# Moving the next group's preparation by two to three units in a fused embedding, selective-scan and quantized-matmul kernel

### What does this kernel compute?

```python
h = lora_down[x] @ lora_up                        # rank 16 -> 1024 channels
u = layernorm(h)
xp = u @ x_proj.T                                 # 32 for dt, 16 for B, 16 for C
dt = softplus(xp[..., :32] @ dt_proj.T + dt_b)
dA = exp(dt[..., None] * A)                       # 16 states per channel
dBx = dt[..., None] * B[:, :, None, :] * u[..., None]
for t in range(128):                              # the scan
    s = dA[t] * s + dBx[t]
    y[t] = (s * C[t]).sum(-1)
h = h + y + D * u
h = h + fp8(layernorm(h)) @ fp8(weight.T) * scales + bias
```

### What was edited?

The tables of places change, and nothing else. The first transposes of the next group's rows move from TensorE's unit 11 to 14, the variance's matmul from 13 to 16, the second transposes from 25 to 28, C from 27 to 30, B from 53 to 54. The jobs of the second, third and fourth channel pair (z, x, u) move by three, three and one units. VectorE's `dt_max`, `u_mul` and variance move with them, its four maxima of the group before by one unit. ScalarE's copies and softplus chains move by one granule (the last softplus and the last `u_out` by none), GpSimd's second split by one granule. The gathers and the first split stay where they are.

```diff
-PE_Z = {2: 1, 16: 2, 30: 3, 44: 4}
-PE_X = {6: 1, 20: 2, 34: 3, 48: 4}
-PE_U = {8: 1, 22: 2, 36: 3, 50: 4}
-PE_E, PE_G, PE_R, PE_C, PE_B = 11, 13, 25, 27, 53
-ACT_SP = {2: 1, 9: 2, 16: 3, 23: 4}
-ACT_UT = {6: 1, 13: 2, 20: 3, 27: 4}
-ACT_ET, ACT_E, ACT_VAR, ACT_R, ACT_C = 3, 7, 9, 14, 15
+PE_Z = {2: 1, 19: 2, 33: 3, 45: 4}
+PE_X = {6: 1, 23: 2, 37: 3, 49: 4}
+PE_U = {8: 1, 25: 2, 39: 3, 51: 4}
+PE_E, PE_G, PE_R, PE_C, PE_B = 14, 16, 28, 30, 54
+ACT_SP = {2: 1, 10: 2, 17: 3, 23: 4}
+ACT_UT = {6: 1, 14: 2, 21: 3, 27: 4}
+ACT_ET, ACT_E, ACT_VAR, ACT_R, ACT_C = 3, 8, 10, 15, 16
 ACT_Y = {1: 6, 5: 7, 9: 0, 13: 1, 17: 2, 21: 3, 25: 4, 29: 5}
 ACT_STATS = {5: 0, 6: 1, 7: 2, 8: 3}
-DVE_MAX = {4: 1, 18: 2, 32: 3, 46: 4}
-DVE_UX = {6: 1, 20: 2, 34: 3, 48: 4}
-DVE_VAR = 13
-DVE_FAR = {9: 0, 10: 1, 11: 2, 12: 3}
+DVE_MAX = {4: 1, 21: 2, 35: 3, 47: 4}
+DVE_UX = {6: 1, 23: 2, 37: 3, 49: 4}
+DVE_VAR = 16
+DVE_FAR = {10: 0, 11: 1, 12: 2, 13: 3}
 POOL_GATHER = {1: (0, 1), 2: (2, 3)}
 ACT_B = 29
 ACT_DIAG = {31: (0, 1), 0: (2, 3), 1: (4, 5), 2: (6, 7)}
-POOL_SPLIT, POOL_RSTD = 4, 8
+POOL_SPLIT, POOL_RSTD = 4, 9
```

### What does the profiler show before the change?

How to read it: one execution, slowest core, us unless ns; L and a number is a source line. 1 busy time by engine, 2 the same in 40 slices (tenths; PEclk the granted TensorE clock), 3 DMA queues, 4 the chain that set the end, 5 groups by cost and what they waited for, 6 DMA issues and landing times. The chain is left out here.

```text
span 3057.9 us, 54985 instructions
## 1 busy us (share of the span) xinstructions
PE 2733.7 (89%) x20242; PEld 1911.1 (62%) x20242; DVE 2770.4 (91%) x1662; ACT 2194.6 (72%) x3950; POOL 2618.1 (86%) x923
## 2 busy tenths in 40 slices
PE   2698989899898989898989999898989899949999
PEld 1476767677676667676767666666767676734443
DVE  6799989999999999898989999999989899977776
ACT  3778786878777877878786978777877878634443
POOL 2699989999998989898999999998989898954444
PEclk9999999999999999998999999999989999979999
DMA  4002020202010010202020201010010202026665
GB/s 133 1 2 84 2 85 1 85 1 71 15 57 29 30 55 2 84 2 84 2 84 2 85 1 57 29 56 31 17 69 2 84 2 84 1 83 209 221 220 174
DMA packets 43583, 178.47 MB, mean 58 GB/s; under 512 B 7273, under 2 KB 9073, under 8 KB 35122
## 3 DMA queue, kind: packets, MB, share of 16 engines
q1 hardware_dynamic: 29714, 136.36, 12.2%
q10 hardware_dynamic: 11552, 37.85, 3.9%
q0 software_dynamic: 2048, 0.53, 0.6%
HBM read 106.01 MB, written 67.63 MB: 57 GB/s over the span
## 5 line engine op out<-in xcount | busy, mean ns | idle before, releaser
L419 POOL TENSOR_TENSOR s_hs<-s_hs,cbc 128x2048 f32<-128x2048 f32 x512 | 2306.8, 4546 | 174.5 <-DVE s_hs L794 166.6
L794 DVE TENSOR_TENSOR_SCAN s_hs<-da,slot 128x1024 f32<-128x1024 f32 x1024 | 2256.6, 2265 | 134.3 <-PE slot L625 117.8
L506 ACT ACTIVATE da<-dtt,s_aneg 128x508 f32<-128x508 f32 x2048 | 1286.3, 706 | 117.2 <-DVE s_hs L794 117.2
L625 PE MATMUL slot<-diag,u_tok 64*128 64x256 f32 x8192 | 1197.7, 412 | 107.8 <-DVE s_hs L794 72.5
L654 PE MATMUL yp<-s_ident,s_hs 128*128 128x128 f32 x8192 | 1136.3, 283 | 5.7 <-POOL s_hs L419 4.6
L654 PEld LDWEIGHTS yp<-s_ident,s_hs 128*128 128x128 f32 x8192 | 898.9, 143 | 313.5 <-issue 256.6
L625 PEld LDWEIGHTS slot<-diag,u_tok 64*128 64x128 f32 x8192 | 726.2, 191 | 386.5 <-DVE s_hs L794 201.8
L945 POOL TENSOR_TENSOR w<-v,m 128x1024 f32<-128x1024 f32 x64 | 150.5, 2351 | 181.1 <-DVE m L1092 181.1
L456 ACT ACTIVATE ez<-pp,knee 128x1024 f32<-128x1024 f32 x64 | 71.3, 1114 | 265.0 <-PE pp L662 265.0
L526 ACT ACTIVATE diag<-id,bmat 128x64 f32<-128x64 f32 x1024 | 250.3, 334 | 0.0
L1020 PE MATMUL acc<-s_wq,qt 128*128 128x512 bf16 x1024 | 243.7, 381 | 0.0
(11 more groups left out here) (153 smaller groups left out, 1477.3 us busy)
## 6 DMA issues: line engine op xcount, KB each, us to landing
cbc<-c_scratch SPq DMA_DIRECT2D x64, 1024.0 KB, 4.9
h_scratch<-h2o SPq DMA_DIRECT2D x16, 2048.0 KB, 7.6
h_in<-h_scratch ACTq DMA_DIRECT2D x64, 512.0 KB, 4.5
out_h<-o SPq DMA_DIRECT2D x64, 512.0 KB, 4.3
s_hs<-in_ffn_wT ACTq DMA_DIRECT2D x8, 512.0 KB, 10.7
s_eraw<-in_lora_down,s_idcur POOLq DMA_INDIRECT x64, 3.6
s_wst<-part SPq DMA_DIRECT2D x6, 129.5 KB
c_scratch<-ct SPq DMA_DIRECT2D x16, 32.0 KB, 1.6
```

The costliest lines, as they stand in the source:

```text
L419: nc.gpsimd.tensor_tensor(h, h, cbc[:, 4 * n:4 * n + 4, :].rearrange("p n (b t) -> p b n t", b=GB), ALU.mult).then_inc(p_ready, 1)
L506: m = nc.scalar.activation(da[:, gi % NDA, :, i, 1:SEQ], dtt[:, (k // 2) % 2, k % 2, :].rearrange("p (b t) -> p b t", b=GB)[:, :, 1:SEQ], ...
L625: m = nc.tensor.matmul(to[:, :, half * HALF:(half + 1) * HALF], ut[rows, (k // 2) % 2, 2 * pr + half, (k % 2) * P:(k % 2 + 1) * P], diag[r ...
L794: nc.vector.tensor_tensor_scan(hs[:, u % NHS, :], da[:, (u // 2) % NDA, 2 * (u % 2):2 * (u % 2) + 2, :, :].rearrange("p b n t -> p (b n t) ...
```

### How fast was the old version?

| | before |
|---|---|
| time, median of 3 runs | 3061.76 us (3060.26 to 3064.26) |
| time of the profiled execution | 3059.68 us |
| its span | 3057.9 us |
| PE busy | 2733.7 us (89%) |
| VectorE (DVE) busy | 2770.4 us (91%) |
| ScalarE (ACT) busy | 2194.6 us (72%) |
| GpSimd (POOL) busy | 2618.1 us (86%) |
| 512 products `cmul` on GpSimd (L419) | 2306.8 us busy, 174.5 us idle before them |
| 1024 scans on VectorE (L794) | 2256.6 us busy, 134.3 us idle before them |
| granted TensorE clock over the span | 0.961 of full speed |

### What was expected?

VectorE (154.4 us busy) and GpSimd (153.8) were taken to share the bound of a 164.0 us body, with a stall passing between engines above it. 4.5 us for 15 groups, 68 us, gave 3062 to 2994 us, range 2981 to 3025.

### What happened to the run time?

Faster: a run takes 2.8% less time than it did.

The changed kernel takes 2977.8 us (median of 4 runs, 2973.3 to 2981.8) against 3063.0 us (4 runs, 3060.3 to 3065.1): 85 us less, ratio 0.9722 with a 95% interval of 0.971 to 0.9733. It is faster, and it lies just under the range that was given.

A forecast was written before the change was run, and what follows sets the result against it.

The forecast's parts named there:

- the range that was given: Whole kernel: 2981 to 3025 us around a forecast of 2994 us.
- which wait, how it travels, and that it ends: Unit 11: TensorE's 7.50 us wait for GpSimd's split costs VectorE 4.56, GpSimd 5.12 us; at unit 14, under 1 us.
- The strongest case against the change: Softplus chains on ScalarE: waits outlast its four-granule lead, costing VectorE 2.2 us at three places per group; 3093 us; slower 0.06.
- the size of the term: Scan stage: 4.5 us won back in each of 15 groups that prepare a next one, 68 us in all.
- a ceiling of 83 us: Scan stage: the most the change could win, 15 times 5.5 us.
- up to about 1 us more: Scan stage: what VectorE might win back beyond its 4.56 us wait, not counted in the 4.5 us.
- the seam stays as it was: Where two groups meet: the stall stays, as the other part of VectorE's 60.1 us of waiting in seven groups.

### Why the gain came, and why it was larger than predicted

**The main cause.** TensorE executes its program in order. In the kernel before it stood 7.5 us in front of the first transposes of the next group's rows in nearly every body, because GpSimd splits those rows only behind its fifth product. Behind those transposes stood the matmuls that feed VectorE's scans. The change places the transposes three units later, behind a reduction that needs the same product of GpSimd anyway, and the wait is gone: VectorE's idle time around the transposes fell from 88.2 to 1.9 us over 15 bodies, which is as much as the 85 us that the kernel gained (3063.0 to 2977.8 us). That this is the cause was shown from both sides. With only the split placed two granules later in the changed kernel, TensorE waited 7.3 us again and the kernel took 3062.1 us, the time of before. With only the transposes, ScalarE's copy of them, the variance and the maxima moved in the kernel before, it took 2974.8 us, the whole gain.

**Right: which wait, how it travels, and that it ends.** The prediction said that TensorE's wait for the split runs the scans dry and ends with the move. It read the stall as one event seen on three engines (TensorE 7.50 us, VectorE 4.56 us, GpSimd 5.12 us) and not as three to be added, and expected the wait to fall to under 1 us. It was 0.51 us in the first body and none in the others.

**Right: the later jobs do no harm.** The strongest case against the change was that softplus chains, which keep less distance on ScalarE, run through its lead of four granules and hold VectorE at three places in each body. ScalarE's idle time in front of those chains stayed about the same (124.8 us between 1000 and 2200 us before, 113.7 us after), and VectorE waited for decays 6.6 us in the whole span, before and after, all of it at the start. Nor do these moves help: with those jobs at their old places and only the transposes, their copy, the variance and the maxima moved, the kernel took 2974.8 us.

**Missed: the size of the term.** This is the step that failed: the sum took 4.5 us as VectorE's loss in each of 15 bodies, 68 us, named a ceiling of 83 us, and gave 2994 us with a lower bound of 2981 us. Measured were 85 us and 2977.8 us. At the transposes 86.3 us were removed, not 68. What the term left out is VectorE's second wait, 1.25 us, right behind the first: the maximum of the group before waited for ScalarE's sum, and ScalarE had stood 3.88 us in front of its copy of the transposes. These are the lines of the kernel before, VectorE's and ScalarE's timelines:

```profile
1111.47 1.22 DVE L833 TENSOR_REDUCE s_far<-junk 128x1024 f32 x1 [1.25 <-ACT junk L548]
...
1105.91 0.59 ACT L477 ACTIVATE et_next<-pp 96x512 bf16<-96x512 bf16 x1 [3.88 <-PE pp L684]
```

Together 5.8 us were lost in each of the 13 later bodies, 3.6 us in the second and 9.4 us in the first, and the prediction had read one later body only. It allowed anything beyond the first wait only as "up to about 1 us more" and left it out of the sum, though the change moves precisely these maxima by a unit and puts the copy behind the sum on ScalarE. Idle time in front of the maxima fell by 18.8 us (34.6 to 15.8), about what lies between 68 and 86.3. That the maxima's new place has a share of its own was shown: with them back at their old units the kernel took 2991.0 us, 13 us more, with a wait of 1.43 us in 14 bodies.

**Missed: the seam stays as it was.** The prediction held fixed what VectorE loses where one body ends and the next begins. It shrank from 62.1 to 50.8 us in all, and it was as small (51.6 us) with the split placed later, when the kernel took the time of before: so this part does not need the wait to be gone, and what it comes from stays open. Most of the seam is a pause of TensorE of 2.2 to 3.3 us at the 13 jumps back of the loop over bodies, 38.6 us before and 34.8 us after, in which the profile shows nothing that it waits for. It is not a fixed cost: it was 23.1 us, and the seam 28.1 us, when the wait in the kernel before was filled with 50 transposes that nobody reads. About 12 us came back as small waits elsewhere, which is why the sum of what both places lost (97.6 us) exceeds the 85.7 us by which VectorE's idle time fell. Two of them, in the body after the change:

```profile
1114.64 4.46 DVE L794 TENSOR_TENSOR_SCAN s_hs<-da,slot 128x1024 f32<-128x1024 f32 x2 [0.24 <-PE slot L625]
...
1119.53 11.16 DVE L794 TENSOR_TENSOR_SCAN s_hs<-da,slot 128x1024 f32<-128x1024 f32 x5 [0.43 <-PE slot L625]
```

**Not seen: the clock.** Behind the 7.5 us wait TensorE worked at half its clock. In the kernel before eight matmuls of the next unit took 2.08 us, against 1.13 us after the change, and eight transposes of the reduction 1.97 us, against 1.09 us:

```profile
1105.81 2.08 PE L625 MATMUL slot<-diag,u_tok 64*128 64x256 f32 x8
1107.82 1.97 PE L654 MATMUL yp<-s_ident,s_hs 128*128 128x128 f32 x8
```

Over 15 bodies TensorE spent about 138 us at the low clock around the transposes before and none after. This nearly doubles the work just where VectorE is waiting for it. How much of the 85 us it makes was not separated: with the wait in the kernel before filled by such idle transposes it took 3030.6 us, 32 us less, but it gained them at the seam, where TensorE's pause also became shorter, and not at the transposes, where waits for ScalarE took the place of those for TensorE.

### What carries over to other kernels?

When an engine with a program in order waits for a value, look for the point behind which it needs the same producer's progress in any case; a job placed there waits for nothing. In a stall that several engines see, count all idle time of the bounding engine until it runs without gaps again, and not only the longest bracket: here the second, of 1.25 us, was a fifth of the loss. Look at the first and last bodies too, since one row of a steady body can miss a larger loss there (9.4 us against 5.8). And a run that fills a wait with idle work changes the length of the program too: here its gain stood at the jump back of a loop.

The Trainium skill, "Perfetto Trace Analysis", section "Optimization Strategy", says that a gap repeating steadily on the engine that should be saturated can mean too few buffers for the next tile. This gap repeated at 5.7 to 5.9 us in 13 bodies and went away by order alone, with the same buffers. The same section advises to find for a gap which instruction will update the awaited semaphore. Here that leads from VectorE's gap of 4.56 us to TensorE's matmuls, and from TensorE's wait of 7.50 us in front of them to GpSimd's split.

### What did the runs show of the hardware?

The granted clock of TensorE has two levels here. The stretches of the wait and behind it in the kernel before (columns: length, busy time of PE, PEld, DVE, ACT, POOL, granted clock, DMA share, GB/s):

```profile
1093.00:1097.70 4.70, 4.66 (x36) 3.21 (x34) 4.70 (x4) 4.58 (x8) 4.37 (x3) 1.00 0.61 186
1097.70:1105.20 7.50, 0.02 (x1) 0.00 (x0) 5.63 (x4) 4.21 (x8) 7.23 (x6) 0.85 0.00 0
1105.20:1109.70 4.50, 4.48 (x20) 3.20 (x20) 1.77 (x1) 3.79 (x6) 4.38 (x1) 0.50 0.00 0
1109.70:1120.00 10.30, 9.29 (x79) 6.97 (x78) 8.98 (x8) 4.65 (x10) 4.82 (x3) 1.00 0.01 2
```

It was 1.00 (2.4 GHz) in the work before the wait, fell within the wait of 7.50 us, stood at 0.50 (1.2 GHz) for the 4.5 us of work behind it, and was 1.00 again afterwards, with TensorE busy all the while. The Trainium skill, "TensorE: Matmul & The Clock Gate", Part 1, says that the gate passes either half or all of the pulses and that activity lifts the throttle; the trace agrees, with levels of 0.50 and 1.00 and a return to 1.00 while TensorE worked.

A loop over bodies shows a pause on TensorE at its jump back: 2.65 to 3.32 us in the kernel before in front of the first unit of bodies 2 to 14 (numbered from 0), and none in bodies 1 and 15, which are not reached by a jump back. It was 2.17 to 3.16 us after the change, and 1.62 to 1.95 us with 50 idle transposes added to each body.

An fp32 128x128 transpose in a row of its kind adds 0.109 us: fifty of one identity took 5.68 us and the eight of a reduction 1.09 us, so 42 more took 4.59 us more.
